# Early fusion block on one core: the masked keys of batch 1, group 1's norm and transposes, output bias, gates and expert tiles rearranged

**Profiler page.** One profiled execution on the slowest core, in us unless ns is written; L12 is line 12 of the kernel. 1 busy time (PEld: TensorE's weight loads), 2 busy tenths in 40 slices (PEclk: granted clock), 3 DMA queues, 4 the chain that ended last, 5 costly groups with the idle time before them and its releaser, 6 DMA issues.

```text
span 298.9 us, 10367 instructions
## 1 busy us (share of the span) xinstructions
PE 239.9 (80%) x3953; PEld 183.9 (62%) x3953; DVE 195.2 (65%) x490; ACT 136.2 (46%) x282; POOL 101.2 (34%) x107
## 2 busy tenths in 40 slices
PE   0588634888989898989888736259999999999992
PEld 0353512656767676767657625127888888888881
DVE  6879891465769797979667873725566565566541
ACT  1055407188686858585857612003433433433330
POOL 5634312064372535352426152022222233322112
PEclk9999995699999999999999985559999999999998
DMA  5799000000303050504051211022121111221000
GB/s 152 247 355 391 5 0 2 0 3 12 135 8 140 2 178 5 178 4 177 4 178 41 67 63 58 3 70 72 35 72 55 48 55 54 90 63 53 20 10 0
DMA packets 7722, 23.21 MB, mean 78 GB/s; under 512 B 1805, under 2 KB 2319, under 8 KB 6529
## 3 DMA queue, kind: packets, MB, share of 16 engines
q1 hardware_dynamic: 5504, 16.52, 15.7%
q0 software_dynamic: 2176, 6.07, 6.6%
HBM read 18.53 MB, written 4.54 MB: 77 GB/s over the span
## 4 chain that ended last, share of the span: by engine, by line
PE 62%; DVE 22%; ACT 6%; issue 5%; DMA 2%; POOL 2%; POOLq 0%; DVEq 0%; SPq 0%; ACTq 0%
PE banks L1488 7%; PE banks L1502 5%; DVE mx_b L841 5%; PE banks L1197 4%; PE banks L1490 4%; PE banks L1489 4%; PE banks L1334 4%; PE banks L1504 4%; PE banks L1503 4%; PE banks L1223 4%; PE banks L1269 4%; PE banks L1213 3%; ACT probs L612 3%; PE banks L1229 2%; PE banks L1260 2%
## 5 line engine op out<-in xcount | busy, mean ns | idle before, releaser
L687 ACT ACTIVATE junk<-banks,col 128x128 f32<-128x128 f32 x112 | 31.9, 368 | 71.3 <-PE banks L1490 71.3
L1488 PE MATMUL banks<-probs,wh 128*128 128x128 f16 x224 | 46.3, 220 | 0.3 <-issue 0.2
L1490 PE MATMUL banks<-probs,wl 128*128 128x128 f16 x224 | 46.0, 218 | 0.0
L1489 PE MATMUL banks<-probs,wh 128*128 128x128 f16 x224 | 45.9, 218 | 0.0
L841 DVE TENSOR_REDUCE mx_b<-banks 128x8 f32<-128x512 f32 (+2 forms) x24 | 26.8, 1144 | 24.4 <-PE banks L1223 24.4
L475 POOL TENSOR_TENSOR wl<-shared,wh 128x1024 f16<-128x1024 f32 x16 | 33.9, 2138 | 20.0 <-ACT wh L638 20.0
L512 POOL DMA_INDIRECT shared<-tokrows,from_rows x14 | 13.9, 996 | 62.4 <-DVE shared L1095 50.8
L1502 PE MATMUL banks<-wh,probs 128*128 x112 | 30.7, 274 | 0.6 <-DVE probs L1104 0.3
L1504 PE MATMUL banks<-wl,probs 128*128 x112 | 30.5, 272 | 0.0
L1503 PE MATMUL banks<-wh,probs 128*128 x112 | 30.5, 272 | 0.0
L1488 PEld LDWEIGHTS banks<-probs,wh 128*128 x224 | 21.6, 96 | 7.6 <-issue 2.7
(11 more groups left out here) (185 smaller groups left out, 605.6 us busy)
## 6 DMA issues: line engine op xcount, KB each, us to landing
shared<-w_exp SPq DMA_DIRECT2D x8, 1024.0 KB, 5.5
tokrows<-rows SPq DMA_DIRECT2D x8, 256.0 KB, 3.8
rb<-rows_b SPq DMA_DIRECT2D x1, 1154.0 KB, 10.1
shared<-w_small SPq DMA_DIRECT2D x2, 512.0 KB, 6.6
shared<-patches SPq DMA_DIRECT2D x3, 296.0 KB, 4.1
shared<-w_patch SPq DMA_DIRECT2D x3, 256.0 KB, 4.4
rb<-rows_b SPq DMA_DIRECT2D x2, 256.0 KB, 4.4
tokrows<-rows SPq DMA_DIRECT2D x8, 64.0 KB
```

Source lines behind the costliest of these rows:

```text
L687: act.activation(gf[:, n, :], hidden[par][n // 4][:, (n % 4) * P:(n % 4 + 1) * P], ACT.Gelu, bias=col[:, bass.ds(e * KF + (6 + n), 1)], sc ...
L1488: mm(o, wh[k][:, bass.ds(at, P)], xs[par][:, 0, k, :], start=k == 0, stop=False)
L1489: mm(o, wh[k][:, bass.ds(at, P)], xs[par][:, 1, k, :], start=False, stop=False)
L1490: last = mm(o, wl[k][:, bass.ds(at, P)], xs[par][:, 0, k, :], start=False, stop=k == K2 - 1)
```

**Old kernel.**

| what | value |
|---|---|
| time, median of 3 runs | 303.15 us (303.12 to 303.56) |
| the profiled execution's own time | 300.92 us |
| its span in the trace | 298.9 us |
| busy, share of the span | PE 239.9 us (80%), DVE 195.2 (65%), ACT 136.2 (46%), POOL 101.2 (34%) |
| the chain that ended last | PE 62%, DVE 22%, ACT 6%, issue 5% |
| 50 to 62 us | PE busy 10.16 of 12, granted clock 0.71 |
| 76 to 150 us (steady batches) | PE 70.13 of 74, DVE 58.98, ACT 53.63, clock 1.00 |
| 176 to 196 us (last gates, sort) | PE 9.16 of 20, DVE 11.49, clock 0.51 |
| 207 to 290 us (experts) | PE 82.65 of 83, clock 1.00 |

**Reference program.**

```python
h = concat([patches @ W + b, layernorm(token + type + pos) * ln_w + ln_b])   # 8 x 165 x 256
x = layernorm(h)
q, k, v = rope(x @ Wq.T + bq), rope(x @ Wk.T + bk), x @ Wv.T + bv            # 16 heads of 16
h = h + softmax(causal(q @ k.T / 4)) @ v @ Wo.T + bo
x = layernorm(h)
e = argmax(x @ Wg + bg)                                                       # one of 4 experts
out = h + gelu(x @ W1[e] + b1[e]) @ W2[e] + b2[e]                             # 256 -> 1024 -> 256
```

**Modification.**

- The weighing of group 1 is cut in two halves that stand between the maxima of batches 0 and 1, its statistics follow, and ScalarE masks batch 1's keys before it normalises group 1 (now into a buffer of its own). The transposes of group 1 move into batch 0, one after the scores, one after the products, both through bank `bQ`.
- The output bias leaves GpSimd: a matmul with a row of ones and two rows that hold the bias's high and low parts is added to each output.
- The gates of text tile 5 and image tile 0 join the four on TensorE; the order of gates, columns and outputs after the loop is new.
- The keep-awake matmuls in front of the first expert tile (10) go; 8 stand between the gates, 8 behind the ranks, 7 behind the row numbers.
- Expert tiles hold 120 tokens instead of 128, and there are still fourteen. The transposes of the second tile come after the fourth block of the first tile's first layer.

```diff
+TS = 120
 CAP = 14
-assert CAP == (B * T + NE * (P - 1)) // P
+assert TS <= P and CAP == (B * T + NE * (TS - 1)) // TS
...
+        bo2 = sb("bo2", [2 * RG, D], f16)
+        bo_hi = sb("bo_hi", [2 * RG, D], f16)
+        ones2 = sb("ones2", [2 * RG, P], f16)
...
-        x1t = [probs[:, i * TG * D:(i + 1) * TG * D].rearrange("p (b n) -> p b n", b=TG) for i in range(2)]
+        x1t = [probs[:, 0:TG * D].rearrange("p (b n) -> p b n", b=TG), sb("x1t1", [P, TG, D], f32)]
...
+        gh = [o[:, 0:KF * TS].rearrange("p (k n) -> p k n", k=KF) for o in old]
...
-        turn = (bank[3], bank[4], *bY)
+        turn = (bank[3], bank[4], bQ, bQ)
...
-        LAST = ((6, 0, 0, 6, P), (1, 1, 3, B + 1, img_rows(1)[1]), (7, 0, 1, 7, P), (2, 1, 4, B + 2, img_rows(2)[1]))
+        LAST = ((5, 0, 1, 5, P), (0, 1, 2, B, img_rows(0)[1]), (6, 0, 0, 6, P), (1, 1, 3, B + 1, img_rows(1)[1]), (7, 0, 1, 7, P), (2, 1, 4, B + 2, img_rows(2)[1]))
...
+        blog = (bS[0], bS[1], bY[0])
...
-            def bias_txt(g):
-
-                pool.wait_ge(txt_n[1].sem, txt_n[1].at(g))
-                h = group(h_txt[:, :, :], g)
-                pool.tensor_tensor(h, h, row("bo").unsqueeze(1).to_broadcast([P, TG, D]), ALU.add).then_inc(txt_bo.sem, 1)
-
-            def bias_img(i):
-                m = img_rows(i)[1]
-                pool.tensor_tensor(h_img[0:m, i, :], h_img[0:m, i, :], row("bo")[0:m, :], ALU.add).then_inc(img_rs, 1)
...
             w_low(*w_halves[0])
-            pool.wait_ge(ld_rows, 16)
-            bias_txt(0)
-            pool.wait_ge(img, 4 * IT + 2)
...
-                if t == 1:
-                    bias_txt(1)
-                if 2 <= t < 2 + IT:
-                    bias_img(t - 2)
...
-                pool.indirect_dma_start(xg[j % 2][:, :], None, tokrows,
-                                        bass.IndirectOffsetOnAxis(from_rows[:, j:j + 1], 0)).then_inc(gat[j % 2], 16)
+                pool.indirect_dma_start(xg[j % 2][0:TS, :], None, tokrows,
+                                        bass.IndirectOffsetOnAxis(from_rows[0:TS, j:j + 1], 0)).then_inc(gat[j % 2], 16)
...
+            def transposed_txt(q):
+                act.wait_ge(tt_ps, q + 1)
+                act.activation(xT[:, 0, :, 2 * q:2 * q + 2, IMG:T],
+                               turn[q][:, :].rearrange("p (k b n) -> p k b n", k=K2, b=2), ACT.Copy).then_inc(tt_hi, 1)
...
                 exps(t)
+                if t == 0:
+                    transposed_txt(2)
                 if t + 1 < B:
                     v_rows(t + 1)
+                if t == 0:
+                    transposed_txt(3)
                 for half in w_of[t][1 if t == 6 else 0:] if t < 7 else []:
...
-            normalise_txt(1, 1)
             keys_by_head(1)
             v_rows(0)
             w_small_high(O_COLS, 5)
+            act.wait_ge(ld_rows, 16)
+            act.activation(bo2[0:1, :], row("bo")[0:1, :], ACT.Copy, scale=WS).then_inc(bo_parts, 1)
+            act.activation(bo_hi[RG:RG + 1, :], row("bo")[RG:RG + 1, :], ACT.Copy, scale=WS).then_inc(bo_parts, 1)
             maxima_high(0)
-            transposed_txt(1)
             w_split(*w_halves[0])
+            normalise_txt(1, 1)
...
-            turned(7)
-            for n in range(len(LAST)):
+            def gate_columns(n):
...
+            gate_columns(0)
+            gate_columns(1)
+            turned(7)
+            for n in range(2, len(LAST)):
+                gate_columns(n)
...
+            def weigh_pair(g, half):
+
+                h = h_txt[:, TG * g + 2 * half:TG * g + 2 * half + 2, :]
+                dve.wait_ge(txt_n[0].sem, txt_n[0].at(g, f"n{2 * half + 1}"))
+                v.tensor_tensor(h, h, over_two(row("ln_w")), ALU.mult).then_inc(txt_b.sem, 1)
+                dve.wait_ge(txt_b.sem, txt_b.at(g, f"w{half}"))
+                v.tensor_tensor(h, h, over_two(row("ln_b")), ALU.add).then_inc(txt_b.sem, 1)
+
+            def weighed_txt(g):
+
                 for k in range(TG):
                     dve.wait_ge(txt_b.sem, txt_b.at(g, f"b{k // 2}"))
                     v.bn_stats(st_txt[:, 1, TG * g + k, :], h_txt[:, TG * g + k, :]).then_inc(txt_b.sem, 1)
                 statistics_txt(1, g)
 
-            def transposed_txt(g):
...
+            def transposed_txt(q):
+                dve.wait_ge(tt_hi, q + 1)
+                x = xT[:, :, :, 2 * q:2 * q + 2, IMG:T]
+                v.tensor_tensor(x[:, 1], turn[q][:, :].rearrange("p (k b n) -> p k b n", k=K2, b=2), x[:, 0],
+                                ALU.subtract).then_inc(tt_lo, 1)
...
+            def rows_only(r, u, buf, m):
+
+                dve.wait_ge(fin_rs[u].sem, fin_rs[u].at(r))
+                v.tensor_scalar(rows[buf][0:m, 0:D], rows[buf][0:m, D:2 * D], gmv[u][0:m, 0:1], grs[u][0:m, :],
+                                ALU.subtract, ALU.mult).then_inc(fin[u].sem, 6)
...
-                if t >= 2:
+                if 2 <= t < 7:
                     gate(t - 2, 0, t % 2, t - 2)
                 if t == 7:
-                    image_gate(0)
+                    rows_only(5, 0, 1, P)
+                    rows_only(0, 1, 2, img_rows(0)[1])
...
+                if t == 0:
+                    transposed_txt(2)
+                    dve.wait_ge(bo_parts, 2)
+                    v.scalar_tensor_tensor(bo2[RG:RG + 1, :], row("bo")[RG:RG + 1, :], WS, bo_hi[RG:RG + 1, :],
+                                           ALU.mult, ALU.subtract).then_inc(bo_ok, 1)
                 normalise(t, 0)
+                if t == 0:
+                    transposed_txt(3)
...
             maxima(0)
-            weigh_txt(1)
+            weigh_pair(1, 0)
             maxima_last(0)
+            weigh_pair(1, 1)
             maxima(1)
             maxima_low(0)
+            weighed_txt(1)
             maxima_last(1)
-            transposed_txt(1)
             dve.wait_ge(ld_rows, 16)
             for t in range(B):
...
-            logits(0)
-            logits(1)
             rows_only(7, 0, 1, P)
+            for n in range(4):
+                logits(n)
             rows_only(2, 1, 4, img_rows(2)[1])
-            logits(2)
-            logits(3)
+            logits(4)
+            logits(5)
...
+            def transpose_txt(g, q):
+                for b in range(2):
+                    at = 2 * q + b
+                    pe.wait_ge(txt_n[1].sem, txt_n[1].at(g, f"n{at}"))
+                    for k in range(K2):
+                        last = nc.tensor.transpose(turn[TG // 2 * g + q][:, (2 * k + b) * P:(2 * k + b + 1) * P],
+                                                   x1t[g][:, at, k * P:(k + 1) * P], ident)
+                last.then_inc(tt_ps, 1)
...
                     if half == 0:
                         pe.wait_ge(v_ok.sem, v_ok.at(b))
-                    if b == 0:
-                        pe.wait_ge(tt_lo, B // 2)
-                    else:
+                    if b >= 1:
...
                     for c, (a, w) in enumerate(((0, owh), (0, owl), (1, owh))):
-                        last = mm(bk[0:m, 0:D], at(a, k), w[:, k, :], start=k == 0 and c == 0, stop=k == K2 - 1 and c == 2)
-                last.then_inc(wops[u].sem, 1)
+                        mm(bk[0:m, 0:D], at(a, k), w[:, k, :], start=k == 0 and c == 0, stop=False)
+                mm(bk[0:m, 0:D], ones2[:, 0:m], bo2[:, :], start=False, stop=True).then_inc(wops[u].sem, 1)
 
             def text_output(b):
                 if b == 0:
                     pe.wait_ge(wsplit_p, 3)
+                    pe.wait_ge(bo_ok, 1)
...
                     text_output(t - 1)
+                else:
+                    pe.wait_ge(nm_lo.sem, nm_lo.at(1))
+                    transpose_txt(1, 0)
                 products(t, 0, range(3))
                 if t + 2 < B:
                     maxima(t + 2)
                 products(t, 0, range(3, 4))
                 products(t, 1)
+                if t == 0:
+                    pe.wait_ge(tt_lo, B // 2 - 1)
+                    transpose_txt(1, 1)
                 if t + 2 < B:
...
-                    if t + 3 == TG:
+                    if t == 0:
                         pe.wait_ge(tt_lo, B // 2)
                     project(t + 3, 0)
                     project(t + 3, 1)
...
             maxima_rows(0)
+            maxima_last(1)
             project(2, 0)
             project(2, 1)
-            maxima_last(1)
-            transpose_txt(1)
             pe.wait_ge(sel_ok, 1)
             for t in range(B):
...
             pe.wait_ge(ex.sem, ex.at(B - 1))
-            pe.wait_ge(ynorm.sem, ynorm.at(B - 1))
             gate_rows(0)
             gate_rows(1)
-            text_output(7)
             gate_logits(0)
             gate_logits(1)
-            image_output(2)
+            keep_awake(8, bS[2], onesb, cb[:, 0:512])
             gate_rows(2)
             gate_rows(3)
+            text_output(7)
+            image_output(2)
             gate_logits(2)
...
+            gate_rows(4)
+            gate_rows(5)
```

(70 more changed lines are left out.)

**Estimate beforehand.** It took VectorE alone to set the pace ahead of batch 0 and TensorE to bound the expert stage. Terms 10.5 - 2 + 4 + 2.5 + 1.7 = 16.7 us took 303.15 to 286.4 us, range 282.5 to 291.5.

**Effect.** New time over old: 0.951, so faster.

The changed kernel takes 288.24 us (median of four, 287.31 to 290.74) against 303.36 (four, 303.12 to 304.29): 0.951 of the time, 95% interval 0.944 to 0.958, 15.1 us less. The profiled execution took 290.74 us, the slowest of the four, its span is 288.8 us.

What follows compares the result with a forecast made beforehand.

Steps and rivals of the forecast that it cites:

- The front order, 10.5 us less 2 that come back: Ahead of batch 0, ScalarE masks batch 1's keys at once: 10.5 us earlier; transposes in batch 0 cost an estimated 2.
- The gates, 4 us: In batch 7 eight dot products leave VectorE's chain, against six gates on TensorE; with the half clock relieved, 4 us less.
- The keep-awake matmuls, 2.5 us: Between sort and first expert tile: ten keep-awake matmuls (4.12 us) run earlier, leaving only the gather's wait; 2.5 us less.
- Tiles of 120, 1.7 us: Expert stage on TensorE: 120 columns save at best 2.3 us on 672 matmuls; part is bound by issue, so 1.7.
- The rival, a clock that falls in the gather's wait and stays down: Keep-awake matmuls end too early, half clock for some 40 us of experts: 20 us lost, 306; slower given 0.03.

**Why the prediction was right in time, and in one term wrong.**

I forecast 286.4 us, between 282.5 and 291.5, and it is 288.24. The main cause is the order of work ahead of batch 0, 6.4 of the 11.8 us that the traced stages show; the gates behind the loop and the keep-awake matmuls in front of the first expert tile follow. The stages are the front (from the first reduction of batch 0's maxima to the first reciprocal of batch 2), the gates (from the first reciprocal of batch 6 to the sort), the way from the row numbers to the first expert tile, where the keep-awake matmuls stood, and the expert tiles: 6.4 + 3.7 + 1.7 + 0 = 11.8 us, where I had 8.5 + 4 + 2.5 + 1.7 = 16.7. Against a second trace of the kernel before the same stages give about 12; that execution and the changed kernel's differ by 13.1 us (303.84 and 290.74), of which 1 lies ahead of the changed stages. The medians differ by 15.1, since the traced execution of the changed kernel was the slowest of its four (290.74, the others 287.3 to 289.0, at a mean granted clock of 0.963 to 0.970 against 0.951). No trace shows in which stage those three were faster. So that the time came within 2 us of the forecast is in part luck: every term was taken too large.

**The front order, 10.5 us less 2 that come back: right in kind, 6.4 measured.** Before, ScalarE normalised group 1 first and masked batch 1's keys behind it, so the last maxima of batch 1 ended 22.6 us after the first reduction began. Now they end 11.8 us after it, 10.8 less, close to what I had worked out. The front takes 58.7 us instead of 65.1; with the old order alone put back it takes 66.8, and the kernel 298.7 instead of 288.24. Two things were left out or sized too small. First, in this trace batch 0 didn't start at the last maxima: TensorE now projects batch 2 ahead of it, 24 matmuls in 3.38 us at half clock (0.50 from 46 to 52 us), where 1.83 is their time at full speed. Batch 0 comes 9.3 us earlier against the first reduction, not 10.5. In the trace of the variant with the keep-awake matmuls put back, whose code is the same up to there, the clock was full from 40 to 57 us: the projection ended before the last maxima, batch 0 started right behind them, 10.9 us earlier than before, and the front took 57.2 us. So the path was as I had it, and the fall of the clock cost 1.5 us of it in the changed kernel's traced execution. Second, batches 0 and 1 gave back 2.9 and not 2: 1.3 in batch 0 by the transposes (16.6 us to the end of batch 2's maxima instead of 15.3), and 1.6 in batch 1, which I had put at nothing.

**What came back in batch 1 is a meeting with GpSimd.** GpSimd's weight split began at 68.50 us and took 2.1 us; VectorE's product mx_w (row maxima times a mask) began beside it at 69.15 and took 1.60 us, to 70.75, where six of the eight take 0.26 (the other long one, 1.24 us at 50.93, stood beside another split). The rotation's difference took 1.13 beside the next split instead of 0.50. The Trainium skill says on the page "SBUF — State Buffer", section "Who interferes with whom", that a VectorE instruction with two SBUF inputs contends with a GpSimd instruction that reads SBUF, that the lock on the ports they share is exclusive, and that the order of issue decides which of them blocks; the trace agrees, the product started second and ends 0.1 us behind the split (68.50 + 2.12). Such a meeting is not new: in the kernel before, the rotation's difference of batch 0 took 1.96 us beside a split (62.78 and 62.25). With those splits held back alone, both operations were short again and batch 1's products followed batch 0's 1.4 us sooner, but a later split then met the same product one batch on (1.84 us) and 1.2 us were lost there. So the price is shown, and that one delay does not save it.

**The gates, 4 us: right, 3.7 measured.** From batch 6 to the sort it takes 23.5 us instead of 27.2. About 2 of the 3.7 us lie in batch 7, where eight dot products left VectorE (7.6 us between the reciprocals of batches 6 and 7 instead of 9.6), the others behind it. With two gates put back on VectorE, in the old order, the stage takes 28.7 us and the kernel 296.75: 2.1 us of that are the dot products in batch 7, the rest is the old order, and keep-awake matmuls that take 3.19 us of the chain at half clock instead of 1.67 at full. Order and clock were not tried apart.

**The keep-awake matmuls, 2.5 us: right in kind, 1.7 measured.** From the row numbers to the first tile's columns it takes 5.9 us instead of 7.6, and the chain there is now the gather's DMA. With the ten put back in front of the tile and the others taken out, it takes 8.1 us and the kernel 293.1. With the spread ones the outputs behind the gates ran at full clock (0.66 us for six matmuls instead of 1.46); eight of them stand on the chain there themselves (1.67 us), and the stage is still 0.8 us shorter with them.

**Tiles of 120, 1.7 us: wrong, nothing measured.** This is the step of the prediction that failed. I took the columns for the limit of most of the first layer because its matmuls start 0.055 us apart. They do start closer now, 0.052 us against 0.056, but a tile's period is 6.44 us against 6.43, and the expert stage 91.9 us against 91.8. With tiles of 64 tokens, and so 64 columns, the period was still 6.40. A spacing within a block is not the pace of the loop: the time that columns free became idle time between blocks (in 38 us of the stage the weight loads waited 8.2 us with 64 columns, 1.5 with 120), and TensorE waits there for no other engine that the profile shows. Which of its instructions set the pace stays open. The Trainium skill, page "TensorE: Matmul & The Clock Gate", section "Wait — 56ns, not 53.3ns?", has the columns divided by 2.4 GHz plus about 2.5 ns from start to start at full clock; the spacing within a block agrees (0.056 and 0.052 us). An estimate from that page would be 672 x 8 / 2.4 GHz = 2.2 us saved, which no stage shows.

**The rival, a clock that falls in the gather's wait and stays down: it fell, and cost nothing there.** The granted clock was full from 189 to 192 us, around the end of the gather's wait, and 0.50 from 193 to 195, when the first tile's matmuls ran and started 0.10 us apart instead of 0.05; at 196 us it was back. In the four variants with tiles of 120 it was back 4 to 6 us behind the first tile's columns too. The expert stage is as long as before, where its first tile ran at full clock (91.9 and 91.8 us); part of that may be the second tile's transposes, which moved too and were not put back.

**What stays open.** Put back one at a time, the parts cost 10.5, 8.5 and 4.9 us against the changed kernel's median, more than the 15.1 together. They were not timed beside it, and two of them bring a loss of their own (a bias operation on the chain, keep-awake matmuls on the chain), so the sizes above are the stages' and not these differences. The output bias was not put back by itself; the steady batches take 57.2 us in both kernels, so its extra matmul, and the work that GpSimd lost, change nothing there.

**What to carry to other kernels.**

Before shrinking a tile, compare the period of the whole loop with the sum of its instruction starts: if blocks are closely packed and the loop has gaps that no engine explains, fewer columns buy nothing. An operation that feeds another engine's long chain goes ahead of the work that only its own engine needs, and what is moved into a later batch is priced with the engine that it will run beside. Filler work that keeps a clock up belongs into waits that are longer than it, not in front of the instruction that ends one; where it stands on the chain, as eight of the matmuls do here (1.67 us), what it gives back behind it has to be measured against that.

**What the runs showed of the hardware.**

TensorE idles 2.9 us ahead of the first projection. In the first trace of the kernel before, the two projections behind it then ran at full clock; in seven others, the kernel before's second among them, the chain has 2.3 to 3.5 us for 24 matmuls (1.83 at full clock in a batch), and the first reduction started at 39.1 to 40.3 us instead of 37.5. Between the two executions of the kernel before this start differs by 2.6 us, 0.6 ahead of the first projection and 2.0 behind its start, as much as one of the parts studied here.

Expert tiles of 64 columns began with TensorE's granted clock at 0.50 up to 207 us, 15 us behind the first tile's columns, where tiles of 120 had it back 4 to 6 us behind them in five traces; the stage with less work took 2.0 us longer (93.9 and 91.9).
